# A gated graph network over 64 graphs: the order in which 80 items of work run, and how far apart a group's layers stand

## The chip, the cores and the metric

The kernel runs on one core of one Trainium2 chip. The metric is device time in microseconds (us) of one execution; the median of three runs is given, with the lowest and the highest. Five engines work side by side, each in its own instruction order: TensorE (PE in the profile; its weight loads are PEld), VectorE (DVE), ScalarE (ACT), GpSimd (POOL) and SyncE (SP), which here only issues DMAs. They wait for each other through semaphores.

## The reference

64 graphs of 128 nodes with 128 features. Rows are normalised, clipped at zero, and go through five layers of message passing with a gated recurrent cell; the input is added at the end.

```python
h = jnp.maximum(_layernorm(x), 0.0)
A = (adj != 0)
for l in range(5):
    m   = h @ weight[l]                          # [b, n, 128]
    agg = einsum('bij,bid->bjd', A, m)
    gi, gh = agg @ w_ih.T + b_ih, h @ w_hh.T + b_hh
    r = sigmoid(i_r + h_r); z = sigmoid(i_z + h_z)
    n = tanh(i_n + r * h_n)
    h = (1 - z) * n + z * h
out = x + h * mask[..., None]
```

## The kernel before, in words

**Items.** Four graphs make a group, so there are 16 groups; one layer of one group is an item, and there are 80 of them. A tile is 128 features by 512 (four graphs of 128 nodes). Within a layer the product with `weight[l]` is folded into the input weights ahead of time, so a group's sums over neighbours come first and the gates after them. Every fp32 operand of a matmul is split into two fp16 halves (HI and LO), and a product is three matmuls.

**The order.** `item_order` (L26) writes the list `ORDER` of pairs (group, layer), and every engine runs one loop over `step`, the position in that list. Position k is called item k below. In the list before, groups 0 to 5 enter one behind the other and one more group every five positions; two layers of one group are at least `APART = 6` positions apart, and of the groups that are ready the one at the lowest layer is taken. `FIRST_AT[g]` is the position of a group's first layer, `LEAVING` holds the positions of the last layers. Before, the last layers all stand at positions 54 to 79, behind the last entry at 55.

**One item, engine by engine.** What each engine does for item k, with the names of the program:

- PE: `from_h(k)` (nine matmuls of 512 columns into `ps_z`, `ps_r`, `ps_hn`), then `aggregate(k+1)` (eight matmuls of 128 columns into `ps_agg`), then `from_agg(k)` (nine matmuls into `ps_r`, `ps_in`, `ps_z`). So item k+1's sums are computed inside step k, between the two halves of item k. A matmul of `from_h` is known by its input `hT_hl` and `whh_hl`, one of `from_agg` by `agg_hl` and `v_hl`, one of `aggregate` by `edges` and `nat`.
- ACT, in step s: `agg_high(s+1)`, `sigmoid_r(s)`, `h_high(s-2)` (the fp16 HI half of the new state), `sigmoid_z(s)`, `tanh(s)`.
- DVE, in step s: `agg_low(s+1)`, `rhn(s)`, `pre_n(s)`, `zdiff(s-1)`, and then what the step has of other work: `result` for a group that leaves, `normalise`, `edge_matrix`, `nat_low` and `statistics` for one that enters.
- POOL, in step s: `update(s-1)` (the new state `hT`), `difference(s)`, `h_low(s-1)` (the LO half), and at some steps `h0` and `root_of_variance` for a group that enters.
- SP: a list of DMAs sorted by due times (`plan`, L235). `turn_h(k)` (L219) turns the new state of item k by a transposing DMA into the tile `nat` from which the group's next layer is aggregated; `turn_h0(g)` (L209) does it for the state that a group enters with; `load` brings the input of a group, `store` its output. SP issues in list order, and each entry first waits for its own semaphore, so a late entry holds up those behind it.

**From one layer to the next.** The next layer of a group needs the state twice: `from_h` reads the halves `hT_hl`, and `aggregate` reads the tile that `turn_h` has landed in `nat`. The path behind item k is: `sigmoid_r`, `rhn`, `pre_n`, `tanh`, `difference`, `zdiff`, `update`, `h_high` (ACT step k+2), `h_low` (POOL step k+1), `turn_h(k)`, and then `aggregate` of the item where that group comes next, which PE runs in the step before that item.

**Entering and leaving.** A group enters by `statistics`, `root_of_variance`, `normalise`, `nat_high`, `nat_low` and `turn_h0`; it leaves by a transpose on PE (`output`, three steps behind its last item), `result` on DVE and `store`. Both use the one PSUM bank `ps_x`; the list `holders` says in which order, and `take_x_bank` waits for the holder before. The weights of layers 3 and 4 also pass through that bank (`v_product`, at the end of PE steps 3 and 4).

Of the kernel before, what the change touches and what calls it, by code (L numbers as in the profile page):

```python
# [17 lines left out]
HI, LO = 0, 1  # L18

LAYERS = 5  # L20
APART = 6
FIRST_GROUPS = 6
ENTER_EVERY = 5


def item_order(groups):  # L26


    enters = [g if g < FIRST_GROUPS else FIRST_GROUPS - 1 + ENTER_EVERY * (g - FIRST_GROUPS + 1) for g in range(groups)]
    layer, seen, order = [0] * groups, {}, []  # L30
    while len(order) < groups * LAYERS:
        at = len(order)
        ready = [g for g in range(groups) if layer[g] < LAYERS and (at - seen[g] >= APART if g in seen else enters[g] <= at)]
        g = min(ready, key=lambda g: (layer[g], seen.get(g, g - groups)))
        order.append((g, layer[g]))
        layer[g] += 1
        seen[g] = at
    return order


def gnn_kernel(nc, x, adj, mask, weight_t, w_ih_t, w_hh_t, b_ih, b_hh, out):
    B, L = x.shape[0], weight_t.shape[1]
    G = B // GRAPHS
# [6 lines left out]
    FIRST_AT = [AT[g, 0] for g in range(G)]  # L50
    assert FIRST_AT == sorted(FIRST_AT)
    LEAVING = [k for k, (g, l) in enumerate(ORDER) if l == L - 1]
# [6 lines left out]
    with ExitStack() as ctx:  # L59
# [86 lines left out]
        LAST = ITEMS - 1  # L146
# [6 lines left out]
            return t[:, i * GRAPHS:(i + 1) * GRAPHS, :].rearrange("p g c -> p (g c)")  # L153


        EARLY = 3
        stat_step = [-1 if g < EARLY else max(-1, FIRST_AT[g] - (4 if g < FIRST_GROUPS else 7)) for g in range(G)]
        norm_step = [-1 if g < EARLY else FIRST_AT[g] - (3 if g < FIRST_GROUPS else 5) for g in range(G)]
        nat_hi_step = [norm_step[g] if g < FIRST_GROUPS else norm_step[g] + 1 for g in range(G)]
        nat_lo_step = [norm_step[g] if g < FIRST_GROUPS else norm_step[g] + 1 for g in range(G)]  # L160
        edge_step = [norm_step[g] if g < FIRST_GROUPS else norm_step[g] + 1 for g in range(G)]
        LATE_V = {3: 3, 4: 4}

        def v_bank(layer):
# [3 lines left out]
        holders = [("norm", g) for g in range(G) if norm_step[g] < 0]  # L168
        for step in range(ITEMS + 3):
            holders += [("v", v) for v, at in LATE_V.items() if at == step]  # L170
            holders += [("norm", g) for g in range(G) if norm_step[g] == step]
            holders += [("out", k) for k in LEAVING if k + 3 == step and k != LAST]

        def take_x_bank(eng, kind, which):
            i = holders.index((kind, which))
# [17 lines left out]
        @block.sync  # L193
        def _(sp):
            def load_x(g):
                sp.dma_start(x_in[g][:, :, :], x_g[g]).then_inc(x_loaded[g], DMA)

            def load_adj(g):
                if g >= ADJ_RING:
                    sp.wait_ge(edges_ready, g - ADJ_RING + 1)  # L200
                sp.dma_start(graphs(adj_in[g % ADJ_RING][:, :]), adj_g[g]).then_inc(adj_loaded[g % ADJ_RING], DMA)

            def load(g):
                load_x(g)
                load_adj(g)

            def turn_h0(g):
                sp.wait_ge(nat0_lo_ready, g + 1)
                sp.dma_start_transpose(hT_hl[g].rearrange("p i (g c) -> p (i g) c", g=GRAPHS),  # L209
                                       flat(nat0[g % NAT0_RING])).then_inc(h0T_loaded[g % NAT0_RING], DMA)  # L210

            def turn_h(k):
                g, l = ORDER[k]
                nxt = AT[g, l + 1]
                i = NAT_OF[nxt]
                sp.wait_ge(h_lo_ready, KEPT_UP_TO[k])
                if i >= NAT_RING:
                    sp.wait_ge(agg_done, comes_back[i - NAT_RING][0] + 1)
                sp.dma_start_transpose(nat[i % NAT_RING][:, :, :],  # L219
                                       hT_hl[g].rearrange("p i c -> p (i c)")).then_inc(nat_loaded[i % NAT_RING], DMA)  # L220

            def store(k):
                g = ORDER[k][0]
                sp.wait_ge(y_ready, LEAVING.index(k) + 1)
                sp.dma_start(out_g[g], x_in[g][:, :, :]).then_inc(stored, DMA)

            for g in range(4):
                load(g)
            def store_last(k):
                for i in range(2):  # L230
                    two = slice(2 * i, 2 * i + 2)
                    sp.wait_ge(last_y, i + 1)
                    sp.dma_start(out_g[LAST_G][:, two, :], x_in[LAST_G][:, two, :]).then_inc(stored, DMA)

            plan = [(k + 4.0, 3, store, k) for k in LEAVING if k != LAST]  # L235
            plan += [(k + 4.0, 4, store_last, k) for k in [LAST]]
            plan += [(max(k + 3.4, nxt - 2.5), 1, turn_h, k) for nxt, k in comes_back]
            plan += [(nat_lo_step[g] + (1.7 if g >= EARLY else g * 0.1), 0, turn_h0, g) for g in range(G)]
            plan += [(max(-0.9, FIRST_AT[g] - 14) + g * 0.01, 2, load, g) for g in range(4, G)]
            for _, _, do, which in sorted(plan, key=lambda p: p[:2]):  # L240
                do(which)
                if do is load and which == 5:
                    sp.dma_start(masks[:, :, :], mask.rearrange("g p b -> p g b")).then_inc(mask_loaded, DMA)
            sp.wait_ge(stored, (G + 1) * DMA)
# [218 lines left out]
        def _(dve):  # L463
# [158 lines left out]
            for step in range(ITEMS):  # L622
                if step + 1 < ITEMS:
                    agg_low(step + 1)
                if step == LAST:
                    zdiff(step - 1)
                    result(step - 2)
                    last_pre_n(0)
                    last_pre_n(1)
                    last_update(0)  # L630
                    last_update(1)
                    last_result(0)
                    last_result(1)
                    result(step - 1)
                if step == LAST - 1:
                    zdiff(step - 1)
                if step < LAST:
                    rhn(step)
                    pre_n(step)
                if 1 <= step < LAST - 1:  # L640
                    zdiff(step - 1)
                if step - 2 in LEAVING and step < LAST:
                    result(step - 2)
                for layer, at in LATE_V.items():
                    if at == step:
                        v_low(layer)
                for g in range(EARLY, G):
                    if nat_lo_step[g] == step and g >= FIRST_GROUPS:
                        nat_low(g)
                    if norm_step[g] == step:  # L650
                        normalise(g)
                    if edge_step[g] == step:
                        edge_matrix(g)
                    if nat_lo_step[g] == step and g < FIRST_GROUPS:
                        nat_low(g)
                    if stat_step[g] == step:
                        statistics(g)
# [105 lines left out]
```

## Time and profile before

| | |
|---|---|
| median of 3 runs | 394.78 us (393.07 to 396.47) |
| profiled execution, its own time | 395.14 us |
| span of that execution, first to last instruction | 393.2 us |
| granted TensorE clock, mean over the span | 0.976 of full speed |
| PE busy | 368.3 us, 94% |
| DVE, ACT, POOL busy | 78%, 71%, 79% |

How to read it: the span lies inside the measured time, so 1.9 us of the profiled execution lie outside the instructions that the profile shows. Times in the rows are us from the start of the span. Matmuls overlap in the pipeline, so PE's busy time is not its work: the distance from the start of one matmul to the start of the next is what a matmul costs, and the duration that a row gives is longer. In brackets stands how long an engine was idle ahead of an instruction, and what ended that idle time.

### The profile page before, as it was taken

How to read it: one execution, taken by the hardware profiler on the slowest of the kernel's cores; microseconds unless marked ns; L12 is line 12 of the kernel's file. 1: busy time of each engine (PE TensorE's matmuls, PEld its weight loads, DVE VectorE, ACT ScalarE, POOL GpSimd, SP SyncE). 2: the span in 40 equal slices, each digit the busy share in tenths (PEclk: the TensorE clock that was granted, in tenths of full speed). 3: DMA queues.
4: the chain of work that ended last, by engine and by line, in shares of the span. 5: the costliest groups of instructions: out<-in, count | busy, mean ns of one | idle time of the engine just before them, and what ended most of it. 6: DMA issues, size and time to landing. Idle time of an engine off the chain costs nothing.

```text
span 393.2 us, 6465 instructions
## 1 busy us (share of the span) xinstructions
PE 368.3 (94%) x2176; PEld 191.4 (49%) x2176; DVE 305.4 (78%) x630; ACT 279.6 (71%) x416; POOL 310.2 (79%) x280
## 2 busy tenths in 40 slices
PE   6568799999999999999999999999999999999981
PEld 5223354455555555545555455555555555555540
DVE  3998788797987878787979878785766767677775
ACT  3354578788878878787888788787786766766641
POOL 2345899999989999999999899999785775855560
PEclk9696999999999999999999999999999999999997
DMA  8595436417161462828162415327243246534212
GB/s 237 130 192 81 77 86 107 108 28 160 26 134 30 80 109 54 135 53 125 37 142 42 86 28 69 67 53 108 54 77 84 56 81 108 108 87 101 54 53 80
DMA packets 112655, 34.72 MB, mean 88 GB/s; under 512 B 87664, under 2 KB 112496, under 8 KB 112624
## 3 DMA queue, kind: packets, MB, share of 16 engines
q1 hardware_dynamic: 111904, 33.60, 43.7%
q10 hardware_dynamic: 720, 0.72, 0.7%
q8 instruction: 17, 0.28, 0.3%
q14 instruction: 14, 0.11, 0.1%
HBM read 9.15 MB, written 4.19 MB: 34 GB/s over the span
## 4 chain that ended last, share of the span: by engine, by line
PE 83%; DVE 6%; POOL 4%; issue 3%; DMA 2%; ACT 1%; POOLq 0%; SPq 0%; DVEq 0%
PE ps_r L269 8%; PE ps_r L267 8%; PE ps_r L268 8%; PE ps_z L268 8%; PE ps_z L267 8%; PE ps_z L269 8%; PE ps_agg L261 4%; PE ps_agg L262 4%; PE ps_hn L267 4%; PE ps_hn L268 4%; PE ps_hn L269 4%; PE ps_in L268 4%; PE ps_in L267 4%; PE ps_in L269 4%; DMA x_in<-in_x 2%
## 5 line engine op out<-in xcount | busy, mean ns | idle before, releaser
L688 POOL TENSOR_TENSOR hT<-n,d 128x512 f32<-128x512 f32 x79 | 100.1, 1267 | 41.6 <-DVE d L516 41.5
L682 POOL TENSOR_TENSOR d<-hT,n 128x512 f32<-128x512 f32 x79 | 102.5, 1297 | 2.6 <-ACT n L383 2.6
L496 DVE TENSOR_TENSOR agg_hl<-ps_agg,agg_hl 128x512 f16<-128x512 f32 x80 | 55.1, 689 | 50.2 <-ACT agg_hl L366 48.9
L383 ACT ACTIVATE n<-t,bih,unscale 128x512 f32<-128x512 f32 x79 | 64.2, 813 | 33.8 <-DVE t L510 33.8
L695 POOL TENSOR_TENSOR hT_hl<-hT,hT_hl 128x512 f16<-128x512 f32 x64 | 74.1, 1157 | 9.6 <-ACT hT_hl L402 9.5
L366 ACT CAST agg_hl<-ps_agg 128x512 f16<-128x512 f32 x80 | 46.8, 584 | 32.8 <-PE ps_agg L262 31.6
L504 DVE SCALAR_TENSOR_TENSOR t<-ps_hn,bhn,r 128x512 f32<-128x512 f32 x79 | 59.1, 748 | 9.9 <-ACT r L370 7.9
L370 ACT ACTIVATE r<-ps_r,bsum,unscale 128x512 f32<-128x512 f32 x79 | 61.6, 779 | 5.2 <-PE ps_r L269 0.5
L376 ACT ACTIVATE ps_z<-ps_z,bsum,unscale 128x512 f32<-128x512 f32 x80 | 60.0, 750 | 7.2 <-PE ps_z L269 6.7
L510 DVE TENSOR_TENSOR t<-ps_in,t 128x512 f32<-128x512 f32 x79 | 54.7, 692 | 8.6 <-DVE t L504 0.5
L516 DVE TENSOR_TENSOR d<-ps_z,d 128x512 f32<-128x512 f32 x79 | 54.0, 683 | 2.5 <-POOL d L682 1.9
L261 PE MATMUL ps_agg<-edges,nat 128*128 128x128 f16 x320 | 44.9, 221 | 3.9 <-DVE nat L490 3.9
L262 PE MATMUL ps_agg<-edges,nat 128*128 128x128 f16 x320 | 44.9, 221 | 0.0
L402 ACT CAST hT_hl<-hT 128x512 f16<-128x512 f32 x64 | 39.1, 611 | 5.5 <-POOL hT L688 5.0
L261 PEld LDWEIGHTS ps_agg<-edges,nat 128*128 128x128 f16 x320 | 31.6, 99 | 13.7 <-DVE nat L490 4.0
L262 PEld LDWEIGHTS ps_agg<-edges,nat 128*128 128x128 f16 x320 | 31.6, 99 | 9.6 <-issue 0.6
L267 PE MATMUL ps_z<-hT_hl,whh_hl 128*128 128x512 f16 x80 | 30.8, 385 | 5.7 <-DMA hT_hl<-nat 5.7
L267 PE MATMUL ps_hn<-hT_hl,whh_hl 128*128 128x512 f16 x80 | 30.9, 386 | 1.2 <-DVE t L504 1.2
L267 PE MATMUL ps_r<-hT_hl,whh_hl 128*128 128x512 f16 x80 | 30.9, 386 | 0.0
L268 PE MATMUL ps_z<-hT_hl,whh_hl 128*128 128x512 f16 x80 | 30.8, 386 | 0.0
L268 PE MATMUL ps_hn<-hT_hl,whh_hl 128*128 128x512 f16 x80 | 30.8, 386 | 0.0
L269 PE MATMUL ps_r<-hT_hl,whh_hl 128*128 128x512 f16 x80 | 30.8, 386 | 0.0
(101 smaller groups left out, 697.9 us busy)
## 6 DMA issues: line engine op xcount, KB each, us to landing
x_in<-in_x SPq DMA_DIRECT2D x16, 256.0 KB, 3.9
adj_in<-in_adj SPq DMA_DIRECT2D x16, 256.0 KB, 4.5
out<-x_in SPq DMA_DIRECT2D x15, 256.0 KB, 2.4
nat<-hT_hl SPq DMA_TRANSPOSE x64, 3.2
wt<-in_weight_t ACTq DMA_DIRECT2D x1, 320.0 KB, 4.5
hT_hl<-nat SPq DMA_TRANSPOSE x16, 3.1
out<-x_in SPq DMA_DIRECT2D x2, 128.0 KB, 2.3
wih<-in_w_ih_t ACTq DMA_DIRECT2D x1, 192.0 KB, 3.2
```

Source lines behind the costliest of these rows:

```text
L261: nc.tensor.matmul(graph(ps_agg, b), src[:, b, :], graph(edges[g], b), start=True, stop=False)
L262: last = nc.tensor.matmul(graph(ps_agg, b), src[:, GRAPHS + b, :], graph(edges[g], b), start=False, stop=True)
L267: nc.tensor.matmul(ps[:, :], w_hi, hl[:, HI, :], start=start, stop=False)
L268: nc.tensor.matmul(ps[:, :], w_lo, hl[:, HI, :], start=False, stop=False)
L269: return nc.tensor.matmul(ps[:, :], w_hi, hl[:, LO, :], start=False, stop=stop)
L370: nc.scalar.activation(r_sb[k % 2][:, :], ps_r[:, :], ACT.Sigmoid, bias=bsum[:, 0:1], scale=unscale[:, 0:1]).then_inc(r_ready, 1)
L376: nc.scalar.activation(z[:, :], z[:, :], ACT.Sigmoid, bias=bsum[:, 1:2], scale=unscale[:, 0:1]).then_inc(z_ready, 1)
L383: nc.scalar.activation(n_sb[k % 2][:, :], t_sb[k % 2][:, :], ACT.Tanh, bias=bih[:, 2:3], scale=unscale[:, 0:1]).then_inc(n_ready, 1)
L504: nc.vector.scalar_tensor_tensor(out=t_sb[k % 2][:, :], in0=ps_hn[:, :], scalar=bhn[:, 0:1], in1=r_sb[k % 2][:, :], op0=ALU.add, op1=ALU.m ...
L682: nc.gpsimd.tensor_tensor(d_sb[k % 2][:, :], hT[g][:, :], n_sb[k % 2][:, :], ALU.subtract).then_inc(diff_ready, 1)
L688: nc.gpsimd.tensor_tensor(hT[g][:, :], n_sb[k % 2][:, :], d_sb[k % 2][:, :], ALU.add).then_inc(h_ready, 1)
L695: nc.gpsimd.tensor_tensor(hT_hl[g][:, LO, :], hT[g][:, :], hT_hl[g][:, HI, :], ALU.subtract).then_inc(h_lo_ready, 1)
```

## The change

The order of the items is made by another rule. Entries are due at steps 0, 1, 2, 3, 6, 10 and then every five; in the list that comes out, groups 0 to 3 stand at positions 0 to 3 and the next at 5, 9, 14, 20 and every five up to 60. A group's layers are due at steps spread evenly between its entry and its leaving, the leaving times mirror the entries, and of the groups whose last item is at least four positions back (`APART = 4`, was 6) the one due first is taken. Groups now enter and leave throughout: the last layers stand at every fifth position from 19 to 59, then at 65, 70, 74 and 76 to 79, and the gaps between two layers of a group are 8 or 9 in most of the list. They are four for group 0 (items 0, 4, 8, 12) and for group 15 (items 67, 71, 75, 79), five at some places near them, and nowhere else under five.

Since entries and outputs now share the bank `ps_x` all along, `entry_steps` looks for the steps at which a group is normalised, away from the steps at which a result is written; `result` moves in the order of `holders` from behind the entry of a step to before it, and on DVE behind `nat_low`. `turn_h` may be due one step earlier.

```diff
-APART = 6
-FIRST_GROUPS = 6
+APART = 4
+FIRST_ENTRIES = (0, 1, 2, 3, 6, 10)
 ENTER_EVERY = 5
...
-    enters = [g if g < FIRST_GROUPS else FIRST_GROUPS - 1 + ENTER_EVERY * (g - FIRST_GROUPS + 1) for g in range(groups)]
+    items = groups * LAYERS
+    enters = [FIRST_ENTRIES[g] if g < len(FIRST_ENTRIES) else FIRST_ENTRIES[-1] + ENTER_EVERY * (g - len(FIRST_ENTRIES) + 1)
+              for g in range(groups)]
+    leaves = [items - 1 - enters[groups - 1 - g] for g in range(groups)]
+
+    def due(g):
+        return enters[g] * (LAYERS - 1 - layer[g]) + leaves[g] * layer[g], g
+
     layer, seen, order = [0] * groups, {}, []
-    while len(order) < groups * LAYERS:
+    while len(order) < items:
         at = len(order)
-        ready = [g for g in range(groups) if layer[g] < LAYERS and (at - seen[g] >= APART if g in seen else enters[g] <= at)]
-        g = min(ready, key=lambda g: (layer[g], seen.get(g, g - groups)))
+        g = min((g for g in range(groups) if layer[g] < LAYERS and at - seen.get(g, -APART) >= APART), key=due)
...
+def entry_steps(first_at, results, first_groups):
+    taken = set(results)
+    stat, norm, before = {}, {}, -1
+    for g in range(first_groups, len(first_at)):
+        n = next(n for n in range(first_at[g] - 5, -2, -1) if n not in taken and n + 1 not in taken)
+        taken |= {n, n + 1}
+        before = next((s for s in range(n - 2, before, -1) if s not in taken), n - 2)
+        taken.add(before)
+        stat[g], norm[g] = before, n
+    return stat, norm
...
-        stat_step = [-1 if g < EARLY else max(-1, FIRST_AT[g] - (4 if g < FIRST_GROUPS else 7)) for g in range(G)]
-        norm_step = [-1 if g < EARLY else FIRST_AT[g] - (3 if g < FIRST_GROUPS else 5) for g in range(G)]
...
+        stat_of, norm_of = entry_steps(FIRST_AT, [k + 2 for k in LEAVING], FIRST_GROUPS)
+        stat_step = [stat_of.get(g, max(-1, FIRST_AT[g] - 4) if g >= EARLY else -1) for g in range(G)]
+        norm_step = [norm_of.get(g, FIRST_AT[g] - 3 if g >= EARLY else -1) for g in range(G)]
...
+            holders += [("out", k) for k in LEAVING if k + 2 == step and k != LAST]
             holders += [("norm", g) for g in range(G) if norm_step[g] == step]
-            holders += [("out", k) for k in LEAVING if k + 3 == step and k != LAST]
...
-            plan += [(max(k + 3.4, nxt - 2.5), 1, turn_h, k) for nxt, k in comes_back]
+            plan += [(max(k + 2.4, nxt - 2.5), 1, turn_h, k) for nxt, k in comes_back]
...
-                if step - 2 in LEAVING and step < LAST:
-                    result(step - 2)
+                for g in range(FIRST_GROUPS, G):
+                    if nat_lo_step[g] == step:
+                        nat_low(g)
...
+                if step - 2 in LEAVING and step < LAST:
+                    result(step - 2)
                 for g in range(EARLY, G):
-                    if nat_lo_step[g] == step and g >= FIRST_GROUPS:
-                        nat_low(g)
```

**How instructions move.** The first place is SP's queue behind the loads of groups 4 and 5 (`x_in5`, `adj_in5` are the last rows of them; `hT_hl2<-nat02` is `turn_h0` of group 2, `nat0<-hT_hl0` is `turn_h` of item 0). Before:

```order
L196 DMA x_in5<-in_x 128x4x128
L201 DMA adj_in5<-in_adj 128x4x128
L243 DMA masks<-in_mask 128x16x4
L196 DMA x_in6<-in_x 128x4x128
L201 DMA adj_in0<-in_adj 128x4x128
L209 DMA_TRANSPOSE hT_hl2<-nat02 128x8x128
L196 DMA x_in7<-in_x 128x4x128
L201 DMA adj_in1<-in_adj 128x4x128
L209 DMA_TRANSPOSE hT_hl3<-nat00 128x8x128
L209 DMA_TRANSPOSE hT_hl4<-nat01 128x8x128
L219 DMA_TRANSPOSE nat0<-hT_hl0 128x8x128
```

With the change:

```order
L218 DMA x_in5<-in_x 128x4x128
L223 DMA adj_in5<-in_adj 128x4x128
L265 DMA masks<-in_mask 128x16x4
L231 DMA_TRANSPOSE hT_hl2<-nat02 128x8x128
L218 DMA x_in6<-in_x 128x4x128
L223 DMA adj_in0<-in_adj 128x4x128
L231 DMA_TRANSPOSE hT_hl3<-nat00 128x8x128
L241 DMA_TRANSPOSE nat0<-hT_hl0 128x8x128
L241 DMA_TRANSPOSE nat1<-hT_hl1 128x8x128
L231 DMA_TRANSPOSE hT_hl4<-nat01 128x8x128
```

The turn of group 2's entry now stands ahead of group 6's load, group 7's load has moved out of this stretch, and the turn of item 0 stands ahead of that of group 4's entry.

The second place is PE's step 3: the end of `from_h(3)`, the first matmuls of `aggregate(4)`. Before, item 4 is group 4's first layer, whose tile comes from DVE and ACT:

```order
L269 MATMUL ps_hn<-hT_hl3,whh_hl 128x512
L261 MATMUL ps_agg<-edges4,nat01 128x128
L262 MATMUL ps_agg<-edges4,nat01 128x128
L261 MATMUL ps_agg<-edges4,nat01 128x128
L262 MATMUL ps_agg<-edges4,nat01 128x128
```

With the change it is group 0's second layer, whose tile is what the turn of item 0 lands:

```order
L291 MATMUL ps_hn<-hT_hl3,whh_hl 128x512
L283 MATMUL ps_agg<-edges0,nat0 128x128
L284 MATMUL ps_agg<-edges0,nat0 128x128
L283 MATMUL ps_agg<-edges0,nat0 128x128
L284 MATMUL ps_agg<-edges0,nat0 128x128
```

The third place is the end of SP's queue, from the turn of item 67 on (`nat3<-hT_hl15`, group 15). With the change:

```order
L241 DMA_TRANSPOSE nat3<-hT_hl15 128x8x128
L241 DMA_TRANSPOSE nat0<-hT_hl13 128x8x128
L241 DMA_TRANSPOSE nat1<-hT_hl14 128x8x128
L241 DMA_TRANSPOSE nat2<-hT_hl11 128x8x128
L241 DMA_TRANSPOSE nat3<-hT_hl15 128x8x128
L241 DMA_TRANSPOSE nat0<-hT_hl12 128x8x128
L247 DMA out<-x_in10 128x4x128
L241 DMA_TRANSPOSE nat1<-hT_hl13 128x8x128
L241 DMA_TRANSPOSE nat2<-hT_hl14 128x8x128
L241 DMA_TRANSPOSE nat3<-hT_hl15 128x8x128
```

Group 15's state is turned at every fourth transpose; before, five other transposes stood between two of group 15.

## Rows read from the trace of the kernel before

**Rows 1.** The page: span, busy time by engine, PE in 40 slices.

```profile
span 393.2 us, 6465 instructions
...
PE 368.3 (94%) x2176; PEld 191.4 (49%) x2176; DVE 305.4 (78%) x630; ACT 279.6 (71%) x416; POOL 310.2 (79%) x280
...
PE   6568799999999999999999999999999999999981
```

**Rows 2.** Timeline, PE, one middle step: start, duration, instruction, [idle before].

```profile
103.11 0.38 PE L267 MATMUL ps_z<-hT_hl,whh_hl 128*128 128x512 f16 x1
...
105.05 0.22 PE L261 MATMUL ps_agg<-edges,nat 128*128 128x128 f16 x1
...
107.44 0.38 PE L267 MATMUL ps_z<-hT_hl,whh_hl 128*128 128x512 f16 x1
```

**Rows 3.** Timeline, PE, the first steps.

```profile
27.30 0.38 PE L269 MATMUL ps_z<-agg_hl,v_hl 128*128 128x512 f16 x1
30.80 0.61 PE L267 MATMUL ps_z<-hT_hl,whh_hl 128*128 128x512 f16 x1 [3.12 <-DMA hT_hl<-nat]
...
37.94 0.38 PE L267 MATMUL ps_z<-hT_hl,whh_hl 128*128 128x512 f16 x1
...
45.34 0.88 PE L308 MATMUL ps_x<-wih,wt 128*128 128x384 f32 x2 [2.90 <-DVE nat L490]
46.06 0.38 PE L267 MATMUL ps_z<-hT_hl,whh_hl 128*128 128x512 f16 x1
```

**Rows 4.** Waits, of PE: us in total, times, longest.

```profile
PE ps_z L267 <- DMA hT_hl<-nat: 5.7, 2, 3.1
```

**Rows 5.** Windows: busy (count) of PE, PEld, DVE, ACT, POOL; granted clock, DMA, GB/s.

```profile
30.00:35.00 5.00, 4.20 (x13) 1.72 (x14) 4.60 (x12) 1.41 (x2) 3.52 (x3) 0.50 0.69 77
```

**Rows 6.** Timeline, DVE, the first steps.

```profile
21.30 0.69 DVE L490 SCALAR_TENSOR_TENSOR nat<-ps_x,nat 128x512 f16<-128x512 f32 x1 [0.34 <-ACT nat L362]
...
28.21 0.86 DVE L472 BATCH_NORM_STATS2 stats<-x_in 128x6 f32<-128x128 f32 x4
...
29.40 0.66 DVE L496 TENSOR_TENSOR agg_hl<-ps_agg,agg_hl 128x512 f16<-128x512 f32 x1
29.97 0.74 DVE L504 SCALAR_TENSOR_TENSOR t<-ps_hn,bhn,r 128x512 f32<-128x512 f32 x1
...
31.42 0.68 DVE L516 TENSOR_TENSOR d<-ps_z,d 128x512 f32<-128x512 f32 x1
```

**Rows 7.** Timeline, SP's queue, the first steps.

```profile
20.23 3.47 SPq L196 DMA_DIRECT2D x_in<-in_x  x1
...
28.31 7.67 SPq L209 DMA_TRANSPOSE hT_hl<-nat  x2
```

**Rows 8.** The page, DMA issues: xcount, KB each, median us to landing.

```profile
nat<-hT_hl SPq DMA_TRANSPOSE x64, 3.2
```

**Rows 9.** Timeline, POOL, the first steps.

```profile
32.18 1.26 POOL L688 TENSOR_TENSOR hT<-n,d 128x512 f32<-128x512 f32 x1 [1.33 <-DVE d L516]
33.40 1.45 POOL L682 TENSOR_TENSOR d<-hT,n 128x512 f32<-128x512 f32 x1
38.21 1.16 POOL L695 TENSOR_TENSOR hT_hl<-hT,hT_hl 128x512 f16<-128x512 f32 x1 [3.36 <-ACT hT_hl L402]
```

**Rows 10.** Timeline, all engines, item 73 (group 15) near the end.

```profile
362.62 0.61 ACT L402 CAST hT_hl<-hT 128x512 f16<-128x512 f32 x1
...
363.31 1.16 POOL L695 TENSOR_TENSOR hT_hl<-hT,hT_hl 128x512 f16<-128x512 f32 x1 [0.59 <-ACT hT_hl L402]
...
364.49 1.23 SPq L219 DMA_TRANSPOSE nat<-hT_hl  x1
...
364.98 0.22 PE L261 MATMUL ps_agg<-edges,nat 128*128 128x128 f16 x1
```

**Rows 11.** Lines: xcount, busy us, mean ns, idle before.

```profile
L674 POOL TENSOR_TENSOR hT<-hT_hl 128x512 f32<-128x512 f16 x16 | 18.6, 1166 | 0.0
...
L669 POOL TENSOR_TENSOR rstd<-var_eps,minus_half 128x4 f32<-128x4 f32 x16 | 16.2, 1014 | 1.3
```

More of the change, by code:

```diff
@@ L153, in part @@
             return t[:, i * GRAPHS:(i + 1) * GRAPHS, :].rearrange("p g c -> p (g c)")
-        EARLY = 3
-        stat_step = [-1 if g < EARLY else max(-1, FIRST_AT[g] - (4 if g < FIRST_GROUPS else 7)) for g in range(G)]
-        norm_step = [-1 if g < EARLY else FIRST_AT[g] - (3 if g < FIRST_GROUPS else 5) for g in range(G)]
-        nat_hi_step = [norm_step[g] if g < FIRST_GROUPS else norm_step[g] + 1 for g in range(G)]
-        nat_lo_step = [norm_step[g] if g < FIRST_GROUPS else norm_step[g] + 1 for g in range(G)]
-        edge_step = [norm_step[g] if g < FIRST_GROUPS else norm_step[g] + 1 for g in range(G)]
+        EARLY, FIRST_GROUPS = 3, 6
+        stat_of, norm_of = entry_steps(FIRST_AT, [k + 2 for k in LEAVING], FIRST_GROUPS)
+        stat_step = [stat_of.get(g, max(-1, FIRST_AT[g] - 4) if g >= EARLY else -1) for g in range(G)]
+        norm_step = [norm_of.get(g, FIRST_AT[g] - 3 if g >= EARLY else -1) for g in range(G)]
+        nat_hi_step = [norm_step[g] + (g >= FIRST_GROUPS) for g in range(G)]
+        nat_lo_step = list(nat_hi_step)
+        edge_step = list(nat_hi_step)
         LATE_V = {3: 3, 4: 4}
```

## The prediction

> **What bounds the kernel now.** I read the page first: PE is busy 94% of a span of 393.2 us, and in tenths of 40 slices it stands at 5 to 8 in the first five, then at 9 until the last two [rows 1]. That is where to look: the head, some 49 us, and the tail. A busy share is an average, so next comes the distance between the starts of two steps in the middle. A step runs from 103.11 to 107.44, which is 4.33 us, and its `aggregate` starts 1.94 us into it [rows 2]; nine matmuls fill those 1.94 us, 0.216 us each. Step 4 starts at 46.06 [rows 3]; 76 steps of 4.33 us from there make 329.1 and end at 375.2, and the 18.0 us left of the span hold the outputs that PE does between the steps and the tail of the last item. So behind step 4 PE runs without a gap, and no order of items makes that part shorter. What can be won lies ahead of 46.06, where PE waits: the waits list has 5.7 us in two pieces for a turned entry state [rows 4], and the timeline shows the longer of these, 3.12 us before step 2, and one of 2.90 us before the weights of layer 3 pass through `ps_x` at 45.34 [rows 3].
>
> The first of those waits costs more than its length. Step 2 starts at 30.80 with a matmul of 0.61 us where others take 0.38, and step 3 starts only at 37.94 [rows 3]; the granted clock from 30 to 35 is 0.50, the lower level of 1.2 GHz [rows 5]. Step 2 lasts 7.14 us instead of 4.33, so this fall of the clock cost 2.8 us. After the 2.90 us of idle time the next matmul takes 0.38 again [rows 3]: there it did not fall.
>
> **What the change gives, in the head.** The turn of group 2's entry now stands ahead of group 6's load. Its data are there at 21.99 (21.30 + 0.69) [rows 6]. SP was held in that load's first issue until 23.70 (20.23 + 3.47) [rows 7], with the turn behind it. Issued at 23.70 at the latest and landing 3.2 us later [rows 8], it is there at 26.9. PE ends step 1 at 27.52 (27.30 + 0.22) [rows 3], so the wait of 3.12 us goes, and the fall of the clock with it. What is late next is `rhn(1)`: 1.19 us of statistics for group 4 leave DVE ahead of it (28.21 to 29.40), so it moves from 29.97 to 28.78 and ends at 29.52 [rows 6]; PE wants it six matmuls into the step, at 28.82, and waits 0.7. Step 3 then starts at 27.52 + 4.33 + 0.7 = 32.55, where it was 37.94.
>
> In step 3 the new wait comes. Item 4 is now group 0's second layer, and `aggregate(4)` wants the turn of item 0 at 32.55 + 1.94 = 34.49. `zdiff(0)` moves with DVE from 31.42 to 30.23 [rows 6]; `update(0)` follows 0.76 behind it at 30.99, `difference(1)` 1.22 later at 32.21, for 1.45 [rows 9]. Before, `h_low(0)` then waited 3.36 us for ACT [rows 9], whose half of the state stands behind `sigmoid_r(2)` and so behind the late step 2; now the matmuls it needs are done by 31.3, and it is ready in time. `h_low(0)` runs from 33.66 to 34.82, and the turn lands at 38.0. PE waits 3.5 us. That is longer than the idle time at which the clock fell, so I let it fall: the remaining 2.39 us of the step take 4.78, to 42.8, and the layer-3 weights 0.72 more (45.34 to 46.06 [rows 3]). The other wait, for `nat_low(4)`, hides in this: from `h_low` to the weights it was 7.13 us on POOL and DVE (38.21 to 45.34 [rows 3, 9]), which from 33.66 gives 40.8. Step 4 starts at 43.5: **2.5 us gained**. With the clock at its full level it would be 40.8 + 0.7 = 41.5, a gain of 4.5.
>
> **What the change costs, behind that.** The path from layer to layer is read where the kernel before runs at full pace. For item 73, `h_high` starts at 362.62, `h_low` at 363.31, the turn is issued at 364.49 [rows 10] and lands 3.2 us later [rows 8], at 367.69. `aggregate(77)`, which would be the next layer's at four positions, starts at 364.98 [rows 10]. Six positions hide that; four do not, and PE waits 367.69 - 364.98 = **2.7 us** with everything behind it in order. At five positions the want is one step, 4.33 us, later and 1.6 us of slack are left, so I cost those gaps at nothing; if POOL were over 1.6 us late there, each would cost the excess.
>
> The gaps of four, beside the one in step 3, are items 8 and 12 of group 0 and 71, 75 and 79 of group 15. The three at the end have the surroundings of item 73, with no entry left on POOL: 3 x 2.7 = 8.1. At items 8 and 12 POOL also has an `h0` of 1.17 us and a square root of 1.01 [rows 11] within two neighbouring steps. Its three operations of a step take 3.9 us at most (1.26 + 1.45 + 1.16 [rows 9]) and nearer 3.7, so two steps spare about 1.2 of these 2.2 us, and the 0.59 us that POOL idles ahead of `h_low` [rows 10] take up more: 0.4 us late. 2 x 3.1 = 6.2.
>
> In the middle the outputs move from the end to every fifth step. PE does the same transposes, DVE at 78% [rows 1] the same results, kept out of the steps of entries. A gain is excluded by PE's gapless run; I take nothing for a loss, because only a DVE late by most of a step would hold an output, and bound it below as a rival.
>
> **The sum.** The profiled execution took 395.1 us, 0.4 more than the median of the runs. 395.1 - 2.5 + 8.1 + 6.2 = 406.9, and with those 0.4 off, **406.5**, which is 3% slower.
>
> **The rivals.**
>
> *The clock falls at more waits.* The idle times to come are 2.7 to 3.1 us, less some 0.2 for the modelled ends of matmuls; 2.90 was harmless and 3.12 was not [rows 3], so those at items 8 and 12 are near the edge. Each fall costs from 2.0 (42.8 against 40.8 in step 3) to 2.8 us (step 2). One more gives 409, two 411.5, three 414. Chance 0.19. The Trainium skill (TensorE: Matmul & The Clock Gate, What's actually happening) holds that the ramp penalty stays below 1% of a typical kernel's span. By that page all falls together would cost 3.9 us at most and the time would end at 404.5 + 3.9 = 408.4. The trace has a fall of 2.8 us in one place alone, so with six waits I keep the rows' higher end.
>
> *The clock holds in step 3 as well.* The gain is 4.5 and the time 404.5. Against it: 3.12 us sufficed at step 2. Chance 0.09.
>
> *PE does other work while `aggregate` waits.* This is the way to a faster kernel: behind the waiting matmuls stand 1.95 us of `from_agg`, then `from_h` of the next item, enough to cover 2.7 us if PE took whatever is ready. Then all five waits vanish and only the gain remains: 395.1 - 4.5 - 0.4 = 390.2. It decides from the first gap of four on. Against it: at 45.34 PE idled 2.90 us before the layer-3 weights [rows 3], though item 4's entry state had been issued by 35.98 (28.31 + 7.67 [rows 7]) and so landed by 39.2; `from_h(4)` did not go first. Chance 0.05.
>
> *The waits are shorter than item 73 says.* If they averaged 1.2 us, the time would be 398, within 1%. The median turn takes 3.2 us [rows 8], so landings would have to halve: 0.05.
>
> *One bank for entries and outputs.* With 11 outputs between entries, a DVE that is late would hold `output` behind `nat_low`: up to 1 us each, 406.5 + 11 = 417. For it: DVE gets the four operations of a result more in every fifth step of the middle. Against it: its 78% [rows 1], and they stand in steps without an entry. Chance 0.06.
>
> **Chances and range.** My forecast has 0.56. A measurement of this kernel tells about 1%, 4 us, from no change. Faster by over 1%: 0.05; within 1%: 0.05; slower: 0.90. The range goes from 402.5 (the clock holds, and each wait is 0.4 shorter) to 413 (two or three more falls).
>
> **What would show it.** Step 2 starting near 27.5 and step 4 near 43.5; among PE's waits, `ps_agg` behind the turn (DMA nat from hT_hl) six times, 3.5 us first, then near 3 and 2.7; a granted clock of 0.50 once, in step 3; no other wait of PE between items 12 and 70. The prediction is wrong if `aggregate` at four positions waits under 1 us, if the entry turn of group 2 still comes after 27.5, or if gaps of five wait too.

## The result and the profile after

The changed kernel took 412.55 us (407.77 to 412.81 in four runs) where the kernel before, on the same chip, took 394.92. The ratio is 1.0425 [1.0379, 1.0471]: slower by 4.2%. The time lies inside the range, at its upper end. The same code, run six more times later, gave 408.65 us (407.56 to 411.52), ratio 1.0372 [1.0336, 1.0408]. That the same kernel spreads over five microseconds is part of the finding.

The profiled execution took 412.45 us with a span of 410.7. Its page, against [rows 1] and [rows 8]:

```profile
span 410.7 us, 6465 instructions
...
PE 374.8 (91%) x2176; PEld 192.6 (47%) x2176; DVE 299.2 (73%) x630; ACT 279.9 (68%) x416; POOL 311.0 (76%) x280
...
PE   6697969879999999999999999999999997998971
...
PEclk9598998969999999999999999999999999899996
...
nat<-hT_hl SPq DMA_TRANSPOSE x64, 3.3
```

PE has as many instructions as before and 6.5 us more of busy time. The digits under 9 now reach to the ninth slice and come back towards the end, from the 34th on; PEclk, the granted clock in tenths, stands at 8, 8 and 6 in the fourth, seventh and ninth, and at 8 in the 35th. The list of PE's waits says what is there (us in total, times, longest):

```profile
PE ps_agg L283 <- DMA nat<-hT_hl: 17.4, 6, 3.6
...
PE ps_z L289 <- DMA hT_hl<-nat: 2.2, 1, 2.2
...
PE ps_hn L289 <- DVE t L526: 0.9, 2, 0.5
```

Six waits of `aggregate` for the turn of a state, 17.4 us, that the kernel before did not have; the waits for entry states went from 5.7 in two pieces [rows 4] to 2.2 in one, which is the one at the start. The timeline of PE shows the six; a row is start, duration, instruction and, in brackets, the idle time before it. First the head, to be read beside [rows 3]:

```profile
27.61 0.38 PE L289 MATMUL ps_z<-hT_hl,whh_hl 128*128 128x512 f16 x1
29.69 0.39 PE L289 MATMUL ps_hn<-hT_hl,whh_hl 128*128 128x512 f16 x1 [0.46 <-DVE t L526]
32.74 0.38 PE L289 MATMUL ps_z<-hT_hl,whh_hl 128*128 128x512 f16 x1
37.86 0.23 PE L283 MATMUL ps_agg<-edges,nat 128*128 128x128 f16 x1 [3.02 <-DMA nat<-hT_hl]
...
42.59 0.38 PE L289 MATMUL ps_z<-hT_hl,whh_hl 128*128 128x512 f16 x1
...
47.57 0.38 PE L289 MATMUL ps_z<-hT_hl,whh_hl 128*128 128x512 f16 x1
```

Step 2 starts at 27.61 (30.80 before), step 3 at 32.74 (37.94), step 5 at 47.57 (51.03): 3.5 us ahead. Then the five waits further on; the `ps_z` rows are starts of the steps that a wait lies in and of the next ones (item 79's step starts at 387.33):

```profile
56.23 0.38 PE L289 MATMUL ps_z<-hT_hl,whh_hl 128*128 128x512 f16 x1
61.45 0.23 PE L283 MATMUL ps_agg<-edges,nat 128*128 128x128 f16 x1 [3.12 <-DMA nat<-hT_hl]
65.37 0.55 PE L289 MATMUL ps_z<-hT_hl,whh_hl 128*128 128x512 f16 x1
...
78.53 0.38 PE L289 MATMUL ps_z<-hT_hl,whh_hl 128*128 128x512 f16 x1
84.21 0.29 PE L283 MATMUL ps_agg<-edges,nat 128*128 128x128 f16 x1 [3.57 <-DMA nat<-hT_hl]
...
88.88 0.63 PE L289 MATMUL ps_z<-hT_hl,whh_hl 128*128 128x512 f16 x1
...
344.85 0.38 PE L289 MATMUL ps_z<-hT_hl,whh_hl 128*128 128x512 f16 x1
349.56 0.29 PE L283 MATMUL ps_agg<-edges,nat 128*128 128x128 f16 x1 [2.60 <-DMA nat<-hT_hl]
...
353.34 0.38 PE L289 MATMUL ps_z<-hT_hl,whh_hl 128*128 128x512 f16 x1
...
366.77 0.38 PE L289 MATMUL ps_z<-hT_hl,whh_hl 128*128 128x512 f16 x1
371.50 0.23 PE L283 MATMUL ps_agg<-edges,nat 128*128 128x128 f16 x1 [2.63 <-DMA nat<-hT_hl]
373.90 0.38 PE L289 MATMUL ps_z<-hT_hl,whh_hl 128*128 128x512 f16 x1
...
391.92 0.23 PE L283 MATMUL ps_agg<-edges,nat 128*128 128x128 f16 x1 [2.48 <-DMA nat<-hT_hl]
```

The wait is the start of `aggregate` less the time it was wanted, 1.94 us into its step. For item 8 that is 61.45 - 58.17 = 3.28, for item 12 3.74, for 71, 75 and 79 2.77, 2.79 and 2.65: together 15.2 us. From `aggregate` to the next step an undisturbed step takes 2.40 (371.50 to 373.90, all matmuls at 0.22 and 0.38). Item 8 took 3.92, item 12 4.67, item 71 3.78, with matmuls of 0.63: the clock fell there, and the windows show it (last columns: granted clock, DMA share, GB/s):

```profile
84.00:87.00 3.00, 2.79 (x13) 1.59 (x14) 0.69 (x1) 1.02 (x2) 0.00 (x0) 0.50 0.95 240
87.00:90.00 3.00, 3.00 (x9) 1.11 (x8) 2.04 (x3) 1.72 (x4) 1.56 (x2) 0.57 0.85 165
348.00:351.00 3.00, 1.45 (x10) 1.14 (x11) 0.00 (x0) 0.37 (x1) 1.27 (x2) 0.67 0.74 141
```

With what ran on at the low clock into the next step, the falls cost 1.7 us at item 8 (1.52, and a next step of 4.50 where 4.33 is usual), 2.6 at item 12 (2.27 and 0.36) and 1.4 at item 71: 5.7. The 3.5 us of the head are what is left there after item 4's own wait and fall. The account closes: -3.5 + 15.2 + 5.7 = 17.4, and 412.45 - 395.1 = 17.35.

### The profile page after: what moved, and what is told of

Same layout as the page of the kernel before. It is cut to its first block, busy times and chain, and to the rows that moved or that the text cites. A ratio compares the mean times of both kernels' runs of the same rounds, so it can differ in the third digit from the quotient of the medians.

```text
span 410.7 us, 6465 instructions
## 1 busy us (share of the span) xinstructions
PE 374.8 (91%) x2176; PEld 192.6 (47%) x2176; DVE 299.2 (73%) x630; ACT 279.9 (68%) x416; POOL 311.0 (76%) x280
## 4 chain that ended last, share of the span: by engine, by line
PE 75%; POOL 7%; DMA 6%; DVE 5%; issue 3%; ACT 2%; POOLq 0%; SPq 0%; DVEq 0%
PE ps_r L291 7%; PE ps_r L290 7%; PE ps_r L289 7%; PE ps_z L289 7%; PE ps_z L290 7%; PE ps_z L291 7%; DMA nat<-hT_hl 5%; PE ps_agg L283 4%; PE ps_agg L284 4%; PE ps_in L289 4%; PE ps_in L290 4%; PE ps_in L291 4%; PE ps_hn L289 3%; PE ps_hn L291 3%; PE ps_hn L290 3%
## 5 line engine op out<-in xcount | busy, mean ns | idle before, releaser
L711 POOL TENSOR_TENSOR hT<-n,d 128x512 f32<-128x512 f32 x79 | 101.7, 1287 | 36.2 <-DVE d L538 36.2
L705 POOL TENSOR_TENSOR d<-hT,n 128x512 f32<-128x512 f32 x79 | 100.9, 1277 | 2.6 <-ACT n L405 2.6
L283 PE MATMUL ps_agg<-edges,nat 128*128 128x128 f16 x320 | 45.9, 224 | 21.3 <-DMA nat<-hT_hl 17.4
L284 PE MATMUL ps_agg<-edges,nat 128*128 128x128 f16 x320 | 45.9, 224 | 0.0
L289 PE MATMUL ps_z<-hT_hl,whh_hl 128*128 128x512 f16 x80 | 31.0, 387 | 2.2 <-DMA hT_hl<-nat 2.2
L291 PE MATMUL ps_r<-agg_hl,v_hl 128*128 128x512 f16 x80 | 31.6, 395 | 0.0
L289 PE MATMUL ps_hn<-hT_hl,whh_hl 128*128 128x512 f16 x80 | 30.6, 382 | 0.9 <-DVE t L526 0.9
L290 PE MATMUL ps_r<-agg_hl,v_hl 128*128 128x512 f16 x80 | 31.4, 393 | 0.0
L289 PE MATMUL ps_in<-agg_hl,v_hl 128*128 128x512 f16 x80 | 31.4, 392 | 0.0
L290 PE MATMUL ps_in<-agg_hl,v_hl 128*128 128x512 f16 x80 | 31.3, 391 | 0.0
```

Of the source, the lines that this page charges most:

```text
L283: nc.tensor.matmul(graph(ps_agg, b), src[:, b, :], graph(edges[g], b), start=True, stop=False)
L284: last = nc.tensor.matmul(graph(ps_agg, b), src[:, GRAPHS + b, :], graph(edges[g], b), start=False, stop=True)
L289: nc.tensor.matmul(ps[:, :], w_hi, hl[:, HI, :], start=start, stop=False)
L290: nc.tensor.matmul(ps[:, :], w_lo, hl[:, HI, :], start=False, stop=False)
L291: return nc.tensor.matmul(ps[:, :], w_hi, hl[:, LO, :], start=False, stop=stop)
L705: nc.gpsimd.tensor_tensor(d_sb[k % 2][:, :], hT[g][:, :], n_sb[k % 2][:, :], ALU.subtract).then_inc(diff_ready, 1)
```

## The experiments

Each kernel is the changed kernel, or the one before where it says so, with one edit; each time stands against runs of the kernel before on the same chip (394.8 to 395.1 us).

### Gaps of five, by the same rule

```
-APART = 4
-FIRST_ENTRIES = (0, 1, 2, 3, 6, 10)
+APART = 5
+FIRST_ENTRIES = (0, 1, 2, 3, 4, 6, 10)
```

Five groups now enter in a row, and the whole list comes out anew; the last layers stand at 22, 28, 33 and so on, in the middle as with the change.

> The changed kernel's rule with five positions at least between two layers of a group (five groups enter in a row, so that there is always one to take). Theory A, gaps of four are the loss: at five the turned state is wanted 4.33 us later, 1.6 us after it lands, so the six waits of PE (18.4 us) and the falls of the clock behind them (5.5 us) go, and what the head gains stays: 386 to 391 us. Theory B, the loss lies in entries and outputs going through one bank all along and in the new mix of work: the time stays above 400 us.

Measured: 392.83 us, ratio 0.9958 [0.9934, 0.9981]. The waits of PE have no `ps_agg` behind a turn of a state any more; what is left is in the head:

```profile
PE ps_z L289 <- DMA hT_hl<-nat: 6.6, 3, 2.7
...
PE ps_x L330 <- DVE nat L512: 1.0, 1, 1.0
```

So it is the gaps of four that cost, and not the spreading of entries and outputs over the middle, which this kernel keeps: behind the head PE runs as densely as before. The time lies above the 386 to 391 expected. In its head step 2 waits 2.69 us, because the turn of group 2's entry state stands behind loads again. In SP's queue a load (L218) holds it (L231), and once issued it lands only 5.9 us later:

```profile
20.33 3.58 SPq L218 DMA_DIRECT2D x_in<-in_x  x1
...
24.50 1.24 SPq L231 DMA_TRANSPOSE hT_hl<-nat  x1
```

That this wait is what the expected time lacks is not shown: the run below that takes it away is no faster.

### The three gaps of four at the end taken away

```
+    tail = [(14, 0), (9, 3), (11, 2), (13, 1), (15, 0), (8, 4), (10, 3), (12, 2), (14, 1), (15, 1), (13, 2), (9, 4), (11, 3),
+            (14, 2), (15, 2), (12, 3), (10, 4), (13, 3), (14, 3), (15, 3), (11, 4), (12, 4), (13, 4), (14, 4), (15, 4)]
...
+    order[-len(tail):] = tail
```

> The changed kernel with its last 25 items in another order, in which group 15 has five positions between its layers; items 0 to 54 as they are. Theory A: the three waits at items 71, 75 and 79 go (2.77 + 2.79 + 2.65 = 8.2 us), and the fall of the clock behind the first of them (1.4 us): 403 us where the clock falls as in the profile, and the head's three waits are still there. Theory B (the waits only move, since the last items cannot be had sooner in any order): within 2 us of the changed kernel's 412.5.

Measured: 401.79 us, ratio 1.0183 [1.0141, 1.0224]. Three waits are left, those at items 4, 8 and 12:

```profile
PE ps_agg L287 <- DMA nat<-hT_hl: 9.6, 3, 3.6
```

The three at the end thus cost 6.9 us (against the repeat) to 10.8 (against the first measurement); the forecast had 8.1 for them. In this profiled execution the clock fell behind items 8 and 12, but not behind item 4, where the wait was 3.02 us as with the change: there it stood at 1.00 from 38 to 41 us, and step 4 started at 41.77.

### One gap of four put into the kernel before

```
...
+    order[73], order[75] = order[75], order[73]
```

Group 15's layer 3 moves from position 73 to 75, and its last layer stays at 79.

> The kernel before with two items changed places (73 and 75), so that group 15's last two layers stand at 75 and 79: one gap of four and nothing else. Theory A: PE waits 2.7 us before aggregate of item 79, and the time is 397.7; 399 to 400 where the clock falls behind it. Theory B (four positions are enough where the rest of the order is the old one): 395.

Measured: 397.41 us, ratio 1.0060 [1.0034, 1.0087], 2.3 us more. One wait appears, which is this:

```profile
374.95 0.23 PE L263 MATMUL ps_agg<-edges,nat 128*128 128x128 f16 x1 [2.48 <-DMA nat<-hT_hl]
```

A single gap of four, in an order that is otherwise the old one, costs its wait of 2.5 us: step 78, in which it lies, lasts 7.42 us where it lasted 4.77. Nothing else of the change is needed for that. This profiled execution took 395.74 us, one of the faster of twelve (395.12 to 399.48) and only 0.6 us above the one profiled before, since its head, which has the old code, came out shorter. Step 2 waited 1.43 us for the entry state instead of 3.12, and step 4 started 2.2 us earlier than in [rows 3]:

```profile
43.84 0.38 PE L269 MATMUL ps_z<-hT_hl,whh_hl 128*128 128x512 f16 x1
```

### Matmuls that fill the wait

Twelve matmuls of 512 columns into `ps_agg`, which `aggregate` then overwrites, stand ahead of the wait for each item four behind its predecessor. They add no result; they keep PE busy.

```
...
+                if late:
+                    for _ in range(FILL):
+                        nc.tensor.matmul(ps_agg[:, :], whh_hl[:, HI, 0:P], edges[g][:, :], start=True, stop=True)
+                    pe.wait_ge(nat_loaded[i % NAT_RING], (i // NAT_RING + 1) * DMA)
```

> The changed kernel with 12 matmuls of 512 columns (2.6 us) on PE ahead of each aggregate that stands four positions behind its group's last item; their result is overwritten. PE is idle 0.1 to 1.2 us there instead of 2.5 to 3.6. Theory A with its term for the clock: the waits stay as long as they are, the clock falls no more, and the time is 412.5 - 5.5 = 407 or a little less, close to the one run of the changed kernel that took 407.8, at a mean clock of 0.975. If the clock has no part in it, the time stays at 412.5; if the fillers delay the real matmuls, it is up to 2 us more.

Measured: 406.19 us (405.92 to 406.40), ratio 1.0296 [1.0256, 1.0335].

```profile
PE ps_agg L290 <- DMA nat<-hT_hl: 1.4, 2, 1.0
```

And its window at item 12 (busy time of the engines, then granted clock, DMA share, GB/s):

```profile
84.00:87.00 3.00, 3.00 (x22) 1.59 (x21) 1.91 (x3) 2.16 (x4) 2.06 (x2) 1.00 1.15 226
```

Of the waits only 1.4 us are left beyond the filler; their time is spent as before (step 11 lasts 8.13 us, which is 4.33 and 3.80), but PE is busy in it, and the clock stays at 1.00 in all six places; at item 12 it was 0.50. The kernel is 2.5 us faster than the repeat and 6.4 faster than the first measurement, and its four runs lie within 0.5 us of each other, where those of the change spread over five. So the falls of the clock are 2.5 to 6.4 us of the loss and, in these runs, nearly all of its spread; the waits, less the gain in the head, are the rest, 11.2 us.

### The path to the turn made shorter

For items with a successor four behind, `h_high` goes ahead of `sigmoid_r` on ACT, and `h_low` ahead of `difference` on POOL.

```
+                if step - 2 in HURRY:
+                    h_high(step - 2)
...
+                if step - 1 in HURRY:
+                    h_low(step - 1)
```

> The changed kernel, in which the state of an item with a gap of four behind it is split sooner: on ACT h_high stands ahead of sigmoid_r, on POOL h_low ahead of difference. Theory A, each wait is the length of the path from update to the landed turn: h_low then starts some 1.2 us sooner (3.4 instead of 4.6 us into ACT's step), so five or six waits are 1.0 to 1.2 us shorter, 6 to 7 us in all, and the shorter waits let the clock fall less often: 401 to 406 us. If the path is not what sets the wait (the DMA queue, or a load beside it), the time stays at 412.

Measured: 408.68 us, ratio 1.0361 [1.0321, 1.0401]. The expectation missed. The waits are 3.1 us shorter in all, where 6 to 7 were expected: 0.6 to 1.0 at items 4, 71, 75 and 79 (2.05, 1.98, 1.78 and 1.63), and nothing to speak of at items 8 and 12 (3.42 and 3.44, where 3.12 and 3.57 stood):

```profile
PE ps_agg L284 <- DMA nat<-hT_hl: 14.3, 6, 3.4
...
PE ps_r L290 <- ACT r L393: 1.3, 3, 0.6
```

POOL, ahead of its turn, waits for ACT's half instead, and `sigmoid_r`, now behind `h_high`, holds PE for 0.64 us at 80.21 and 0.21 at 33.46. At items 8 and 12 the transfer took longer besides. `h_low(8)` and the `aggregate` behind its turn show it:

```profile
79.55 1.16 POOL L721 TENSOR_TENSOR hT_hl<-hT,hT_hl 128x512 f16<-128x512 f32 x1 [0.73 <-ACT hT_hl L425]
...
85.25 0.23 PE L284 MATMUL ps_agg<-edges,nat 128*128 128x128 f16 x1 [3.44 <-DMA nat<-hT_hl]
```

The turn landed 4.5 us behind its issue, and so did that for item 8; with the change it was 3.2 and 3.4. So the other theory, that the transfer sets the wait, has a part in these two. Why it took longer there stays open. In this execution the clock fell behind items 8, 12 and 71, the last after only 1.98 us of idle time.

### The head: turn first, in the kernel before

The load of group 6 moves behind group 2's turn; nothing else of the change.

```
-            plan += [(max(-0.9, FIRST_AT[g] - 14) + g * 0.01, 2, load, g) for g in range(4, G)]
+            plan += [(-0.75 if g == 6 else max(-0.9, FIRST_AT[g] - 14) + g * 0.01, 2, load, g) for g in range(4, G)]
```

> The kernel before with one entry of SP's list moved: the load of group 6 behind the turn of group 2's entry. Theory A, the head's gain comes from this place: step 2 starts at 27.6 instead of 30.8 and at the full clock, step 3 near 33.9 (the statistics of group 4 still stand ahead of rhn), the weights of layer 3 at 42 instead of 45.3 (POOL's difference ends at 34.9, plus 7.1), step 4 near 42.7 instead of 46.06: 3.3 us faster, 391.6. Rival: the turn is as late as before, or the wait for the weights of layer 3 takes all of it back: within 1 us of 394.9.

Measured: 394.59 us, ratio 0.9987 [0.9963, 1.0011]: no gain.

```profile
27.48 0.38 PE L267 MATMUL ps_z<-hT_hl,whh_hl 128*128 128x512 f16 x1
...
33.78 0.38 PE L267 MATMUL ps_z<-hT_hl,whh_hl 128*128 128x512 f16 x1
...
42.83 1.14 PE L308 MATMUL ps_x<-wih,wt 128*128 128x384 f32 x2 [2.46 <-DVE nat L490]
43.77 0.63 PE L267 MATMUL ps_z<-hT_hl,whh_hl 128*128 128x512 f16 x1
...
50.22 0.38 PE L267 MATMUL ps_z<-hT_hl,whh_hl 128*128 128x512 f16 x1
```

Step 2 starts 3.3 us earlier and step 3 4.2 earlier, as expected; step 4 is 2.3 earlier (43.77 against 46.06), where 3.4 were expected. But then the clock falls, after an idle time of 2.46 us where 2.90 had left it up before, and steps 4 to 5 take 6.45 us. At 50.22 only 0.8 us of the lead is left. The order of SP's queue is what brings step 2 forward, as the prediction says; alone it is worth nothing that can be measured.

### Both together, in three variants

Gaps of five with that load moved, and the turn of an entry ahead of the turn of item 0:

```
-            plan += [(max(k + 2.4, nxt - 2.5), 1, turn_h, k) for nxt, k in comes_back]
+            plan += [(max(k + 3.4, nxt - 2.5), 1, turn_h, k) for nxt, k in comes_back]
...
```

> The order with five positions at least, and SP's list put right for it: the load of group 6 behind the turn of group 2's entry, and the turn of group 4's entry ahead of the turn of item 0. In the run of that order step 2 waited 2.7 us for the one and step 4 1.6 us for the other. Theory A (in the head the time is that of what SP and POOL bring last): 3 to 4 us less, 389 to 390. If what comes behind takes it back, as when the kernel before had its load moved (step 4 came 2.3 us sooner, and a fall of the clock gave it back), within 1 us of 392.8.

Measured: 394.03 us, ratio 0.9967 [0.9949, 0.9986]. The head's steps came forward to 39.63 for step 4 (41.59 without it), and it was given back in the next step, where the clock fell again behind a wait for group 5's entry:

```profile
46.88 1.62 PE L330 MATMUL ps_x<-wih,wt 128*128 128x384 f32 x2 [2.74 <-DVE nat L512]
48.29 0.63 PE L289 MATMUL ps_z<-hT_hl,whh_hl 128*128 128x512 f16 x1
```

The same with transposes before and after the first `aggregate`, 16 and 11 of them, to keep the clock up at the start:

```
+            for i in range(HOLD[0]):
+                nc.tensor.transpose(graph(ps_r, i % GRAPHS), ident[:, :], ident[:, :])
             aggregate(0)
+            for i in range(HOLD[1]):
+                nc.tensor.transpose(graph(ps_r, i % GRAPHS), ident[:, :], ident[:, :])
```

> The same, with 16 and 11 more transposes of the identity on PE where it is idle ahead of aggregate(0) and of from_h(0), into a bank that from_h(0) overwrites. In all profiles so far the clock is at its lower level from the first matmul of from_h(0) at 15.3 to about 19.5, which costs 2.1 us of PE. Theory A: the clock stays up, step 1 starts 2 us sooner, and 1 to 2 us of it are left at the end, since step 1 then waits longer for rhn(0): about 388. If rhn and the entry turns set step 2 alone, no gain on the run beside it.

Measured: 394.28 us, ratio 0.9978 [0.9953, 1.0002]: no gain, although the granted clock from 12 to 18 us is 1.00 now (0.56 and 0.50 in the two halves without them). PE's waits have a new one, 2.1 us for `r` on ACT, and behind it and a wait of 1.18 us the clock fell instead from 24.7 to 30.6 (0.50 in the windows), so that step 2 started at 30.63, where it was 27.42 in the run beside.

And with group 5 entering a position later and group 6's norm one step later, so that group 5 is normalised behind the weights of layer 4:

```
-FIRST_ENTRIES = (0, 1, 2, 3, 4, 6, 10)
+FIRST_ENTRIES = (0, 1, 2, 3, 4, 8, 10)
...
-        n = next(n for n in range(first_at[g] - 5, -2, -1) if n not in taken and n + 1 not in taken)
+        n = next(n for n in range(first_at[g] - (4 if g == first_groups else 5), -2, -1) if n not in taken and n + 1 not in taken)
```

> Five positions at least, SP's list put right, and group 5 entering at position 7 instead of 6 and normalised behind the weights of layer 4, so that these no longer wait for its nat_low (2.7 us of PE and a fall of the clock in the run with the list put right). Theory A: step 4 starts at 39.6, step 5 near 44.7 instead of 48.3, and nothing takes it back: 390 to 391. If something else is late in its place (the two rows of statistics that now stand in DVE's step 3, group 6's entry), 393 to 394.

Measured: 393.08 us, ratio 0.9954 [0.9932, 0.9976].

```profile
44.85 0.38 PE L289 MATMUL ps_z<-hT_hl,whh_hl 128*128 128x512 f16 x1
...
52.21 0.61 PE L289 MATMUL ps_r<-hT_hl,whh_hl 128*128 128x512 f16 x1 [2.15 <-ACT r L392]
57.57 0.38 PE L289 MATMUL ps_z<-hT_hl,whh_hl 128*128 128x512 f16 x1
```

Step 5 starts at 44.85, 2.9 us ahead of the plain gaps of five, and in the step behind it PE waits 2.15 us for ACT, and then the clock is down. Three times something was taken out of the head, and a later wait with a fall of the clock took its place. These kernels and the plain gaps of five are 0.2 to 0.5% faster than the kernel before (the interval of the one with transposes reaches past 1), and not told apart from each other. They are the best found, 3.5 to 4.8% faster than the change by its two measurements.

### The change once more

> The changed kernel itself once more, for its spread. Three runs took 412.5 to 412.8 at a mean clock of 0.958 and one 407.8 at 0.975. Theory A with the clock's falls behind waits: times from 407 to 413, the longer the lower the mean clock, and no run under 406, which the waits alone give. If the four runs were one time with one odd run, 412.5 throughout.

Measured: 408.65 us (407.56 to 411.52). The waits are the same (17.3 us, six times), but in this profiled execution, of span 406.7, the clock fell behind items 4 and 8 only. Item 12:

```profile
84.30 0.23 PE L283 MATMUL ps_agg<-edges,nat 128*128 128x128 f16 x1 [3.61 <-DMA nat<-hT_hl]
...
86.70 0.38 PE L289 MATMUL ps_z<-hT_hl,whh_hl 128*128 128x512 f16 x1
```

An idle time of 3.61 us, and then 2.40 us to the next step: no fall. In the other execution 3.57 us stood at the same place, and the clock fell.

## Why the prediction was right, and where it was not

**The gain in the head** was 3.5 us at step 4 (42.59 for 46.06) and still at step 5, instead of 2.5, between these two executions. Against the execution with items 73 and 75 exchanged, whose head has the old code and whose step 4 starts at 43.84, it is 1.2: the head of the kernel before varies by itself. The order of events held: turn ahead of load, step 2 at 27.61 (forecast 27.52), the wait for `rhn(1)` next (0.46; 0.7), step 3 at 32.74 (32.55), the turn of item 0 at 37.86 (38.0). One agreement in it is luck. The turn of group 2 was issued earlier than forecast and took longer to land than the median that the forecast used, 4.6 us for 3.2:

```profile
22.11 2.69 SPq L231 DMA_TRANSPOSE hT_hl<-nat  x1
```

It was there at 26.7 (forecast 26.9). The fall behind item 0's turn was priced too high: from `aggregate(4)` to step 4 it took 4.73 us where 2.40 and 0.72 for the layer-3 weights make 3.12, so 1.6 us and not 2.4, since matmuls at either end of that stretch ran at the full level.

**The waits of the gaps of four** were the cause and nearly of the size forecast: 2.77, 2.79 and 2.65 for 2.7 at the end; 3.28 and 3.74 for 3.1 at items 8 and 12. The sum of 15.2 stands against 14.3. One gap of four put into the kernel before, and the change without any, show it from both sides. Too small was POOL's lateness for item 12, read as 0.4 and measured as 1.0. The POOL rows show why:

```profile
75.09 1.17 POOL L718 TENSOR_TENSOR hT_hl<-hT,hT_hl 128x512 f16<-128x512 f32 x1
76.20 1.16 POOL L697 TENSOR_TENSOR hT<-hT_hl 128x512 f32<-128x512 f16 x1
77.31 1.28 POOL L711 TENSOR_TENSOR hT<-n,d 128x512 f32<-128x512 f32 x1
...
79.77 1.16 POOL L718 TENSOR_TENSOR hT_hl<-hT,hT_hl 128x512 f16<-128x512 f32 x1
```

The `h0` of 1.16 us (L697) stands inside the step, between one item's `h_low` and the next item's `update`. POOL has no gap from 70.14 on, and the square root (1.01 us at 71.66) lies in that stretch too; which of the two makes `h_low(8)` late was not separated. From `h_low(8)` to `aggregate(12)` it is 84.21 - 79.77 = 4.44 us, so a wait of 2.7 would have had `h_low(8)` at 78.7. I had let most of both go in the time that two steps spare.

**The falls of the clock** are the term that was mis-sized. The forecast put one fall into the sum, at item 4, and gave more falls a chance of 0.19 (409 to 414). Four came in the first execution, for 5.7 us beyond the one in the sum, and two in the second; the rival in which the clock holds in step 3 came true in the run without the gaps of four at the end, where step 4 started at 41.77 for the 41.5 forecast. With the clock held up, the twelve filling matmuls, the change takes 406.2; the forecast's case without any fall was 404.5, and of the 1.7 us between them 0.9 is what the waits were longer. So the likeliest case had the waits and too few falls: of that rival's times, 412.55 lies between those for two and three more, and 408.65 by that for one more.

There the prediction also weighed a rule: by the Trainium skill (TensorE: Matmul & The Clock Gate, What's actually happening) the ramp penalty is below 1% of a typical kernel's span. That is said there of a kernel's first matmuls; to hold it for all falls together was the prediction's own step. In the first profiled execution the four falls cost 1.6 + 1.7 + 2.6 + 1.4 = 7.3 us of 410.7, 1.8%: the measurement decides against that step. In the repeat the two falls, 1.6 and 1.7 us, are 0.8%. Both sums leave out the slow matmuls at the start. The same section of the Trainium skill calls the number of slow matmuls at a kernel's start variable from run to run; the two executions show the like in the middle of a kernel.

**The rivals that did not come.** PE did not take other work while `aggregate` waited: every wait stands with everything behind it. The waits were not shorter. Gaps of five cost nothing, in the change and in the kernel that has none shorter. Entries and outputs spread over the middle held nothing: between items 12 and 70 no wait of PE appears.

**What stays open.** What lets the clock fall at one wait and not at another of the same length was not found; only that work put into the wait keeps it up. And the head resists: each wait that was taken out there came back within two steps, as a wait for another engine, a fall of the clock or both, and no run showed a gain above 0.5%.

## What to carry to other kernels

When an order of work brings dependent pieces closer together, read the whole path from one to the next (operations on every engine, and the transfer's landing) against the steps between them, in a stretch where the kernel runs at full pace; here four steps fell 2.7 us short and five covered it, and that decided that the change loses. Price an idle stretch of the matrix engine with its length and, in a range, with a fall of its clock behind it, and count every such stretch, not only the longest. A wait taken out of a kernel's first steps is a gain only if the engine that is late next has slack; follow the lead for two or three steps before counting it.

## What the runs showed of the hardware

- The granted clock falls behind some idle stretches of 2.0 to 3.6 us and not behind others. Length alone does not say which: 1.98 (item 71 with the path shortened), 2.46 (turn first), 2.60 (item 71) and 3.57 (item 12) were followed by matmuls of 0.63 us; 2.63 (item 75), 2.90 [rows 3], 3.02 (item 4 without the gaps of four at the end) and 3.61 (item 12, the repeat) were not.
- One fall cost 1.4 to 2.8 us (item 71 here, step 2 in [rows 3]), so that a wait of 2.6 us and its fall together can cost half as much again as the wait.
- Matmuls whose result is thrown away, put into the wait, kept the clock at 1.00 and brought the spread of four runs from 5.0 us down to 0.5.
- A transposing DMA of the same size (128x8x128) took 3.2 us from issue to landing in the median, but not everywhere: the entry turn of group 2 took 6.5 in the kernel before (issued at 24.29), 5.9 with gaps of five (24.50) and 4.6 with the change (22.11), and two turns of a state took 4.5 with the path shortened.
